# Six scatters of rows instead of four beside each chunk's masks

### What does this kernel compute?

```python
x = conv_attention(x)            # 7x7 windows, 4 heads of 16; 3x3, 5x5, 7x7 depthwise; FFN; layer norm
t = x.reshape(B, H * W, C)
t = t + recurrence(layer_norm(t))   # W_ih, W_hh, tanh
xt = t.reshape(-1, C)
top_p, top_idx = top_k(softmax(xt @ Wr + br), 2)
out = sum over the two experts of weight * (gelu(norm(xt) @ W1 + b1) @ W2 + b2)
```

### What was edited?

Each of chunks 1 to 7 in attention scatters six columns instead of four. LATE, the number of a pass's columns that are scattered in the norms, becomes 64 - 7 * 6 = 22 instead of 36. The total is the same. Behind the last pass, the columns from LATE on are scattered outside any attention.

```diff
-LATE = 36
+EACH = 6
+LATE = 64 - 7 * EACH
...
-                    scatter(i - 1, LATE + 4 * (c - 1), LATE + 4 * c)
-                    pool.wait_ge(described.h, described.upto(i, LATE + CHUNKS - 8 * CHUNKS + 4 * c))
+                    scatter(i - 1, LATE + EACH * (c - 1), LATE + EACH * c)
+                    pool.wait_ge(described.h, described.upto(i, LATE + CHUNKS - 8 * CHUNKS + EACH * c))
```

### Where does the old version spend its time?

The page is one execution under the profiler, slowest core; times in us unless marked ns, Lnnn a source line. Parts: engine busy times, 40 slices in busy tenths (PEclk is TensorE's granted clock), DMA queues, the critical chain, the costliest instruction groups (busy, mean ns, idle before and its releaser), DMA issues.

```text
span 4634.0 us, 102715 instructions
## 1 busy us (share of the span) xinstructions
PE 3991.2 (86%) x29839; PEld 2667.1 (58%) x29839; DVE 2964.3 (64%) x7301; ACT 2358.6 (51%) x4528; POOL 2676.1 (58%) x3113
## 2 busy tenths in 40 slices
PE   0889999898999989989999899997169999999996
PEld 0757667576675766757667576674045555555553
DVE  2646657566574665746657466574158888888885
ACT  0444545545454454544545445454047666666664
POOL 1345545455454555545555455455537777777777
PEclk9999999999999999999999999998579999999998
DMA  9200101101011110111101111010022222222221
GB/s 284 57 22 18 38 16 41 32 23 38 16 41 30 25 37 17 41 30 25 37 17 41 30 24 37 17 41 15 16 60 76 76 76 74 77 75 76 74 67 29
DMA packets 358574, 215.85 MB, mean 47 GB/s; under 512 B 230355, under 2 KB 332232, under 8 KB 358138
## 3 DMA queue, kind: packets, MB, share of 16 engines
q1 hardware_dynamic: 265498, 125.82, 11.0%
q0 software_dynamic: 63744, 53.26, 4.0%
q10 hardware_dynamic: 28896, 31.20, 2.1%
HBM read 91.70 MB, written 89.99 MB: 39 GB/s over the span
## 4 chain that ended last, share of the span: by engine, by line
PE 37%; issue 17%; DVE 14%; POOL 12%; DMA 10%; ACT 4%; ACTq 2%; DVEq 2%; POOLq 1%; SPq 0%
DMA out_y<-orow,ids 8%; PE banks L1754 4%; POOL k_heads L660 4%; POOL rows_scratch L691 3%; POOL v_heads L671 3%; PE banks L1574 3%; PE banks L1498 3%; DVE weighed L1412 2%; PE banks L1528 2%; PE banks L1560 2%; ACTq L762 2%; PE banks L1563 2%; PE banks L1538 2%; POOL out_y L747 2%; PE banks L1601 2%
## 5 line engine op out<-in xcount | busy, mean ns | idle before, releaser
L691 POOL DMA_INDIRECT rows_scratch<-rows,pos_u x1096 | 1072.4, 978 | 895.3 <-DVEq L1302 479.0
L747 POOL DMA_INDIRECT out_y<-orow,ids x896 | 927.8, 1035 | 330.3 <-issue 245.9
L660 POOL TENSOR_SCALAR k_heads<-k_sb,const 128x392 f32<-128x392 f32 x516 | 311.7, 616 | 636.3 <-ACT k_sb L791 544.0
L952 ACT ACTIVATE g<-banks,bst 128x512 f32<-128x512 f32 x896 | 565.7, 684 | 189.6 <-PE banks L1830 189.4
L1498 PE MATMUL banks<-k_heads,q_diag 128*128 128x196 f32 x2048 | 474.6, 356 | 121.0 <-POOL k_heads L660 67.6
L797 ACT ACTIVATE probs<-probs 128x392 f32<-128x392 f32 x512 | 274.0, 536 | 589.2 <-DVE probs L1059 584.6
L1830 PE MATMUL banks<-xs,wst 128*128 128x512 f32 x1792 | 474.4, 407 | 67.6 <-DVE bst L1376 59.2
L1841 PE MATMUL banks<-g,w2st 128*64 128x512 f32 x1792 | 435.2, 606 | 0.0
L1498 PEld LDWEIGHTS banks<-k_heads,q_diag 128*128 128x128 f32 x2048 | 335.6, 195 | 154.2 <-DVE probs L1059 79.2
L1830 PEld LDWEIGHTS banks<-xs,wst 128*128 128x128 f32 x1792 | 321.3, 189 | 164.7 <-issue 100.9
L1055 DVE TENSOR_REDUCE mx<-banks 128x8 f32<-128x392 f32 x512 | 286.5, 560 | 106.9 <-PE banks L1498 69.4
(11 more groups left out here) (237 smaller groups left out, 7540.3 us busy)
## 6 DMA issues: line engine op xcount, KB each, us to landing
v_all<-v_tok SPq DMA_DIRECT2D x516, 64.0 KB, 2.1
rows_scratch<-pad ACTq DMA_DIRECT2D x14, 2176.0 KB, 20.5
rl<-rows_scratch SPq DMA_DIRECT2D x224, 136.0 KB, 2.1
w2st<-in_W2pair SPq DMA_DIRECT2D x224, 128.0 KB
x_in<-in_x SPq DMA_DIRECT2D x272, 98.0 KB
rows_scratch<-rows,pos_u POOLq DMA_INDIRECT x1096, 2.2
out_y<-orow,ids POOLq DMA_INDIRECT x896
w2st<-in_b2pair SPq DMA_DIRECT2D x224, 0.5 KB
```

Of the source, the lines that this page charges most:

```text
L660: last = nc.gpsimd.tensor_scalar(k_heads[:, c % 2, :, h, :], k_sb[:, 0], headmask[:, h:h + 1], 1.0, ALU.mult, ALU.mult)
L691: nc.gpsimd.indirect_dma_start(rows_dram, bass.IndirectOffsetOnAxis(ap=pos_u[:, col:col + 1], axis=0), rows[:, col, :], None, bounds_check ...
L747: nc.gpsimd.indirect_dma_start(out_rows, bass.IndirectOffsetOnAxis(ap=ids[:, k % 4, r:r + 1], axis=0), orow[:, k % 4, r, :], None, bounds_ ...
L952: nc.scalar.activation(g[:, k % 2, j, :], bank(j), ACT.Gelu, bias=bst[:, k % 2, j % 2, j // 2:j // 2 + 1]).then_inc(g_done.h, 1)
```

### What were the times without the change?

| what | value |
|---|---|
| median of 3 runs | 4626.4 us (4625.72 to 4631.65) |
| profiled execution, its own time | 4635.81 us |
| its span in the trace | 4634.0 us |
| busy, share of the span | PE 86%, DVE 64%, POOL 58%, ACT 51% |
| scatters of rows (L691) | 1096, 978 ns each |
| start of k_heads, chunks 3 and 4 of the first pass | 156.72 and 167.44 us |
| idle of GpSimd before each of these two | 3.10 and 3.08 us, for k_sb of ScalarE |
| start of k_heads for chunk 1 of two passes in a row | 1297.01 and 1490.66 us |

### What happened to the run time?

Slower: a run takes 4.0% more time than it did.

| | before | after |
|---|---|---|
| median, 8 runs each | 4628.77 us (4625.39 to 4632.08) | 4815.37 us (4809.75 to 4823.25) |
| ratio after / before | | 1.0404, 95% interval 1.0393 to 1.0416 |
| profiled execution, its span | 4635.81, 4634.0 us | 4818.54, 4816.6 us |
| busy, PE / DVE / ACT / POOL | 86 / 64 / 51 / 58% | 83 / 61 / 49 / 56% |

A forecast was written before the change was run, and what follows sets the result against it. The prediction took GpSimd to pace attention from the second chunk on, about level with the rest. It summed 4626.4 + 210 (attention) + 17.7 (end), norms giving nothing, to 4854; it said 4850 us, range 4800 to 4885.

The forecast's parts named there:

- GpSimd paces attention, and two more scatters a chunk cost 14 us a pass.: Attention, chunks 1 to 6: two more scatters cost 2.5 us a chunk; about 14 us a pass, 210 us in 15 passes.
- GpSimd is the engine that paces attention already before the change.: Attention from the second chunk: GpSimd runs without pause, 10.6 us between key masks; the rest needs 10.7 to 11 us.
- TensorE makes up 1.2 us a pass, so 15.2 become 14.: Attention: six times 2.5 us are 15.2 us a pass, less about 1.2 us as TensorE clears its backlog while waiting.
- The norms give back nothing, since GpSimd waits 27 us behind them.: Norms: fourteen fewer scatters free 17.7 us of GpSimd but save nothing; GpSimd already waits 27.17 us for the next keys.
- The other side that the prediction named: Norms: scatters slow VectorE or TensorE, so 17.7 us a pass return, giving 4589 us; faster by over 0.2%: chance 0.03.
- The end grows by 17.7 us.: Behind the last pass: 42 scatters left instead of 28 lengthen TensorE's turning of rows by 17.7 us.

### Why was the prediction right in its sign and cause, and 35 us too high?

The change made the kernel slower by 186.6 us (4628.77 to 4815.37 us); 4850 us had been forecast, within 4800 to 4885. The main cause is GpSimd's own time ahead of the next chunk's masks: two more scatters, 2.5 us a chunk, made attention 13.8 us longer in each of 15 passes, 207 us.

- *GpSimd paces attention, and two more scatters a chunk cost 14 us a pass.* Right as to the change: masks came 13.81 us apart instead of 11.33, and attention grew by 13.8 us. That it is the engine's time, not the transfers, was shown from both sides. With four scatters and 2.3 us of masking done twice the kernel took 4825.27 us. With six scatters and 2.5 us of masks left out it took 4634.48 us, the time of before.
- *GpSimd is the engine that paces attention already before the change.* Too strong, though the prediction also called GpSimd and the rest about level. The step that it read, 10.6 us from masks to masks, was one of the shortest; the mean is 11.33. With three scatters a chunk the masks came closer together (11.02 us), yet attention stayed at 116.56 us, and the kernel took 4631.49 us, no change. In one pass of each kernel, TensorE's waits for key masks fell from 3.5 us to none, and its waits for ScalarE's rows rose from 0.3 to 3.8 us; why these rose is not shown. Going from three scatters to four cost nothing, going from four to six cost 13.8 us a pass.
- *TensorE makes up 1.2 us a pass, so 15.2 become 14.* The total was met, its parts were not: 0.69 us came back between the masks of chunks 0 and 1 and 1.45 us behind the masks of chunk 7, but the step from chunk 1 to chunk 2 lost 3.54 us instead of 2.5. That these cancelled to about 1.2 us is luck.
- *The norms give back nothing, since GpSimd waits 27 us behind them.* The norms are the stage behind attention, in which the other scatters run, around GpSimd's regrouping of the next input. This is the step that failed, and by more than the whole miss: the norms became 2.56 us shorter in each of 16 passes, 40.9 us. GpSimd's end was off the path, as said, but the place of its regrouping was not. In the kernel before it ran beside VectorE's rs_parts, for which TensorE waits; behind eleven scatters instead of eighteen it is done before rs_parts starts. Moving the regrouping alone, with all 36 scatters left in the norms and four in each chunk, took the kernel to 4602.18 us, 0.6% faster, and the norms from 76.56 to 74.39 us. The gain has two parts. Over all 16 passes TensorE's waits for rs_parts fell from 31.7 to 18.1 us, 0.85 us a pass. And TensorE was busy for 68.96 instead of 70.45 us a pass of the norms with the same multiplications, at a mean granted clock of 0.994 instead of 0.971. Part of this clock is gained in the first 6 us of the norms (0.93 instead of 0.87), ahead of the regrouping, and why is not shown. The remaining 0.4 us a pass of the change (TensorE busy for 68.53 us, clock 0.998) was not isolated either.
- *The other side that the prediction named: scatters slow VectorE or TensorE in the norms, and 17.7 us a pass come back.* 2.56 us came back, and most of it through the regrouping, not through the scatters.
- *The end grows by 17.7 us.* Right: 18.4 us. Behind the last pass TensorE's turning of rows took 41.5 to 41.6 us in all three kernels with 28 scatters left, 60.4 to 60.5 us in both with 42, and 32.6 us with 21. The end as a whole varies more, 1409.9 to 1416.4 us with 28 left, so that 18.4 came so near to 17.7 is in part luck.

The sum was then 207 instead of 210, 18.4 instead of 17.7, and 40.9 less where 0 stood.

The timelines of the kernel before show the meeting in one pass, GpSimd, VectorE and then TensorE; the second fence is VectorE in the kernel with the regrouping behind 11 scatters:

```profile
1813.62 4.18 POOL L645 TENSOR_SCALAR xo<-x_in 98x1024 f32<-98x1024 f32 x4 [0.31 <-DMA rows_scratch<-rows,pos_u]
1815.83 2.18 DVE L1089 TENSOR_TENSOR rs_parts<-lnw,rs_parts 32x196 fp32r<-32x196 f32 x2
1818.07 0.69 PE L1590 MATMUL banks<-rs_parts,from_rows 128*128 128x196 f32 x4 [1.74 <-DVE rs_parts L1089]
```

```profile
1415.52 0.72 DVE L1090 TENSOR_TENSOR rs_parts<-lnw,rs_parts 32x196 fp32r<-32x196 f32 x2
```

Two of these instructions take 2.18 us inside the regrouping and 0.72 us outside it. The windows of TensorE show what followed in many passes (stretch, its length, TensorE's busy time and instructions, granted clock, share of DMA, GB/s). First one pass of the kernel before, where TensorE waited 1.63 us for rs_parts up to 1430.97, then the same pass with the regrouping behind 11 scatters:

```profile
1428.00:1431.00 3.00, 1.26 (x10) 1.00 0.00 0
1431.00:1434.00 3.00, 2.42 (x9) 0.63 0.03 9
1434.00:1437.00 3.00, 3.00 (x10) 0.50 0.07 18
```

```profile
1415.00:1418.00 3.00, 2.17 (x16) 1.00 0.10 27
1418.00:1421.00 3.00, 2.06 (x11) 1.00 0.07 18
1421.00:1424.00 3.00, 2.93 (x16) 1.00 0.07 20
```

In the kernel before, the granted clock fell between 24 and 36 us behind the start of the norms in 11 of 16 passes; with the regrouping moved, and in the kernel after, it was 1.00 there in all 16.

The Trainium skill, in the page "GPSIMD Engine Reference", section "Key points", says that GpSimd shares its SBUF interfaces with VectorE and contends with VectorE instructions that have two SBUF inputs. rs_parts is one such, and this trace agrees (2.18 against 0.72 us).

### What carries over to other kernels?

An in-order engine that feeds the pacing engine through double buffers has a budget per step; work moved onto it can be free while it does not set the pace, and costs most of its time beyond. Here the fourth scatter a chunk was free, and of the 15.2 us a pass of the fifth and sixth 13.8 were paid. So compare the feeder's cycle with the length of the whole stage, not with the distance of its own steps: with three scatters a chunk instead of four GpSimd's steps were 0.31 us shorter, and the stage was not. And when work is taken out of a stage, ask also what it moves in time: what runs beside it may count for more than what was taken away.

### What did the runs show of the hardware?

- A GpSimd elementwise instruction stretched a VectorE instruction with two SBUF inputs (rs_parts) from 0.36 to 1.09 us. The scatters did not: with the regrouping behind 11 scatters, the two rs_parts at 1415.52 run beside these scatters and take 0.36 us each, and the mean of all 128 is 356 ns. Timeline of GpSimd of that kernel:

```profile
1414.76 0.96 POOL L692 DMA_INDIRECT rows_scratch<-rows,pos_u  x1 [0.30 <-issue]
1416.03 1.05 POOL L692 DMA_INDIRECT rows_scratch<-rows,pos_u  x1 [0.30 <-issue]
```

- A lower clock followed TensorE's waits for masks. The windows of the kernel after around one wait of 4.01 us (stretch, its length, TensorE's busy time and instructions, granted clock, share of DMA, GB/s):

```profile
1413.00:1415.00 2.00, 2.00 (x26) 1.00 0.10 27
1415.00:1417.00 2.00, 0.48 (x16) 1.00 0.36 77
1417.00:1419.00 2.00, 0.00 (x0) 1.00 0.40 85
1419.00:1421.00 2.00, 1.50 (x6) 0.79 0.04 8
1421.00:1423.00 2.00, 2.00 (x5) 0.50 0.00 0
1423.00:1425.00 2.00, 2.00 (x24) 0.86 0.05 13
1425.00:1427.00 2.00, 2.00 (x19) 1.00 0.11 31
```

  TensorE stood idle, then worked at the lower level of 1.2 GHz (0.50) before it was back at 2.4. Over one pass of attention of each kernel the granted clock was 0.97 before and 0.95 after, and TensorE was busy for 109.41 instead of 106.02 us with the same matrix multiplications. How much of this lengthened attention is not shown, since GpSimd ran without a pause through chunks 2 to 7 meanwhile.
